# A wide source for accumulating DMAs, and a power moved ahead of an issue, in a fused attention and feed-forward kernel

## The chip, the cores and the metric

The kernel runs on one core of a Trainium2 chip. The metric is device time of one execution in microseconds (us). Three timed executions of the kernel before gave 280.08 to 280.77 us, with a median of 280.61 us. A core has five engines with a queue of instructions each: TensorE (PE in the profile, its weight loads PEld), VectorE (DVE), ScalarE (ACT), GpSimd (POOL) and SyncE (SP). A queue runs in order, and the engines meet through semaphores. DMA transfers are issued from a queue and carried by 16 DMA engines.

## What is computed

Input `x` and context `c` have 128 sequences of 64 rows with 128 features, in float32, which makes 8192 rows. Cut to what matters:

```
x  = x + xattn(layernorm(x), c, c)        # cross attention block
x  = x + ffn(layernorm(x))                # fp8-quantised linear layer

xattn(q, k, v):
    f   = (v - softmax(-sid(q, k) / sqrt(D)) @ v) @ W_diff.T + b_diff + q
    h   = layernorm(f, ln_g, ln_b)
    out = gelu(h @ W1.T + b1) @ W2.T + b2 + f
    return layernorm(out, ln_g, ln_b)
ffn(x):
    return e4m3(x) @ e4m3(Wf).T + bf
```

`b2` and `bf` are rows of 128 numbers that are added to every row of the data. They are the two bias rows of this case.

## The kernel before

The 8192 rows lie on 128 partitions as 64 tiles of 128 features. Four tiles make a chunk of 512 columns, 2 KB in a partition, and there are 16 chunks. Each engine's program is written out by hand and has three stages. In each, `run_steps` runs a function `phase1`, `phase2` or `phase3` once a step n, and in a step an engine works on several chunks: `at(lag)` is chunk n - lag. The order on a queue is the order of the code, and semaphores carry the dependences.

- Stage 1 loads x and the context, normalises x and takes tanh of both sides.
- Stage 2 does the attention. Its result f stands in the buffer `F` (DVE, L696). At the end of the stage, DVE scales chunk 0 to h (`take_h`, L665), centres the row `b2_r` (`centre_row`: L553, L555, L557, which subtract the row's mean) and signals `rows_ready`. Both stand in the step in which `k = at(2)` is chunk 14. Chunk 15 follows a step later.
- Stage 3 does the rest for all chunks. PE transposes h (L909), and ACT and DVE split the transposed chunk into an upper part `hTh` (L455) and a lower part `hTl` (L769). PE multiplies with W1 (L879 to L881) only when both parts of the chunk are there, ACT takes gelu (L517), and PE multiplies with W2 (L889). DVE adds that to F (`output`, L715), ACT squares it, and GpSimd adds epsilon and takes the power -0.5 (L383, L385). DVE makes x1 from it (`residual`, L722 and L727), its statistics (L755, L586 to L601), GpSimd takes the power of x1's variance (L394, signal `x1_rstd`), and DVE normalises x1 to fp8 (`xq`, L760). PE transposes (L913) and multiplies with Wf (L928), ACT copies out (L540, L543), DVE adds to F (`result`, L734), and SP stores the chunk (L293).

The bias rows are not added by an engine. GpSimd issues DMAs that read a row and add it to F in place (`accum_op=ALU.add`): b2 to F of chunk n (L378, once h has been made of it), and bf to F of chunk n - 4 (L389, once xq has been made of it). `output` waits for the first (`b2_added`) and `result` for the second (`bf_added`). Each DMA moves 256 KB. Its source is a row of 128 numbers that is read four times over (`over_tiles`), so source and destination are described as 128 partitions x 4 tiles x 128 numbers.

The order of a step on GpSimd in stage 3 is: b2 DMA of chunk n, the two operations for chunk n - 2, bf DMA of chunk n - 4, power for chunk n - 3. `TQ`, 16 chunks wide, holds tanh of the left side until stage 2 has read it. In stage 3, its first 8 chunk widths are the gelu buffer `hid_c`. `HB` is 4 and `C` is 512.

Of the kernel before, what the change touches and what calls it, by code (L numbers as in the profile page):

```python
# [10 lines left out]
ALU = mybir.AluOpType  # L11
# [21 lines left out]
def wait(eng, sem, count):  # L33

    if isinstance(count, int) and count <= 0:
        return
    eng.wait_ge(sem, count)


def is_chunk(k, n):  # L40

    return isinstance(k.n, int) and k.n == n
# [8 lines left out]
def xattn_ffn_kernel(nc, x, ctx_in, W_diff, b_diff, ln_g, ln_b, W1, b1, W2, b2, Wf, bf, out):  # L51
# [18 lines left out]
    HB = HID // P  # L70
# [3 lines left out]
    C = G * D  # L74
    NC = T // G
# [6 lines left out]
    with ExitStack() as ctx:  # L82
        def sb(name, shape, dt=F32):
            return ctx.enter_context(nc.sbuf_tensor(name, shape, dt))

        def sem(name):
            return ctx.enter_context(nc.semaphore(name))
# [6 lines left out]
        TQ = TQK[:, 0:T * D]  # L94
        TK = TQK[:, T * D:2 * T * D]
        F = sb("F", [P, T * D])
# [29 lines left out]
        bd_r, b2_r, g_r, b_r, bf_r = (rows[:, i * D:(i + 1) * D] for i in range(5))  # L126
# [26 lines left out]


        hid_c = TQ[:, 0:2 * HB * C]
        h_c = q_c
        xq_c = ctx_c[:, 0:C // 2].bitcast(F8)
        xqT_c = ctx_c[:, C:2 * C].bitcast(BF16)
# [14 lines left out]
        def chunk(t, k, width=C):  # L173
            return t[:, bass.ds(k.n * width, width)] if not isinstance(k.n, int) else t[:, k.n * width:(k.n + 1) * width]

        def buf(t, k, width=C):
            return t[:, k.buf * width:(k.buf + 1) * width]
# [14 lines left out]
        def tiles(ap):  # L192
            return ap.rearrange("p (t d) -> p t d", d=D)
# [10 lines left out]
        def over_tiles(row):  # L204
            return row.unsqueeze(1).broadcast_to([P, G, D])
# [4 lines left out]
        def pv_chunk(k):  # L210
# [8 lines left out]
        row_step, bd_ready, b1_ready = sem("row_step"), sem("bd_ready"), sem("b1_ready")  # L219
        br_in, sel_step, sel_ready, hl_step, bd_hl_ready = (  # L220
            sem("br_in"), sem("sel_step"), sem("sel_ready"), sem("hl_step"), sem("bd_hl_ready"))
        rows_ready, wd_ps, wd_sb, w_ps, w_sb = (
            sem("rows_ready"), sem("wd_ps"), sem("wd_sb"), sem("w_ps"), sem("w_sb"))
# [3 lines left out]
        b2_added = [sem(f"b2_added{i}") for i in range(3)]  # L227
        bf_added = [sem(f"bf_added{i}") for i in range(3)]
# [24 lines left out]
        xq_ready, xqT_ps, xqT_sb, ff_ps, r16_ready, y_ready = (  # L253
            sem("xq_ready"), sem("xqT_ps"), sem("xqT_sb"), sem("ff_ps"), sem("r16_ready"), sem("y_ready"))
# [46 lines left out]
        def _(pool):  # L301
# [72 lines left out]
            def phase3(at):  # L374
                k = at(0)
                if k.live:
                    pool.wait_ge(h_ready, k.n + 1)
                    pool.dma_start(tiles(chunk(F, k)), over_tiles(b2_r), accum_op=ALU.add).then_inc(b2_added[k.n % 3], 16)  # L378
                k = at(2)
                if k.live:  # L380
                    pool.wait_ge(ovar_ready, k.n + 1)
                    wait(pool, xn_ready, k.n - 1)
                    pool.tensor_tensor(buf(ovar, k, G), buf(sso, k, G), eps_c[:, 0:G], ALU.add).then_inc(oeps_ready, 1)  # L383
                    pool.wait_ge(oeps_ready, k.n + 1)
                    pool.tensor_tensor(buf(orstd, k, G), buf(ovar, k, G), pow_c[:, 0:G], ALU.pow).then_inc(orstd_ready, 1)  # L385
                k = at(4)
                if k.live:
                    pool.wait_ge(xq_ready, k.n + 1)
                    pool.dma_start(tiles(chunk(F, k)), over_tiles(bf_r), accum_op=ALU.add).then_inc(bf_added[k.n % 3], 16)  # L389
                k = at(3)  # L390
                if k.live:
                    pool.wait_ge(x1_var, k.n + 1)
                    wait(pool, xq_ready, k.n - 1)
                    pool.tensor_tensor(buf(xrstd, k, G), buf(xvar, k, G), pow_c[:, 0:G], ALU.pow).then_inc(x1_rstd, 1)  # L394


            late = slice(EARLY * G, NC * G)
# [151 lines left out]
        def _(dve):  # L549
            def centre_row(row, steps_before):  # L550

                n = steps_before
                dve.tensor_reduce(row_mean[:, :], row, AX.X, ALU.add).then_inc(row_step, 1)  # L553
                dve.wait_ge(row_step, n + 1)
                dve.tensor_scalar(row_mean[:, :], row_mean[:, :], 1.0 / D, None, ALU.mult).then_inc(row_step, 1)  # L555
                dve.wait_ge(row_step, n + 2)
                return dve.tensor_scalar(row, row, row_mean[:, :], None, ALU.subtract)  # L557
# [110 lines left out]
            def phase2(at):  # L668
                k = at(0)
                if k.live:  # L670
                    dve.wait_ge(kpart, k.n + 1)
                    for i in range(G):
                        last = dve.scalar_tensor_tensor(out=tile(diff_c, k, i), in0=all_tile(TQ, k, i),  # L673
                                                        scalar=per_tile(GAINQ, k, i, 1),
                                                        in1=tile(diff_c, k, i), op0=ALU.mult, op1=ALU.add)
                    last.then_inc(diff_ready, 1)
                    dve.wait_ge(ln_ready, k.n + 1)
                    if is_chunk(k, 0):
                        dve.wait_ge(lratio, 1)
                    for i in range(G):  # L680
                        last = dve.scalar_tensor_tensor(out=ln_tile(1, k, i), in0=ln_tile(0, k, i),  # L681
                                                        scalar=per_tile(LRATIO, k, i, 1), in1=ln_tile(1, k, i),
                                                        op0=ALU.add, op1=ALU.subtract)
                    last.then_inc(lr_ready, 1)
                k = at(2)
                if k.live:
                    dve.wait_ge(ep_ps, k.n + 1)
                    for hb in range(2):
                        o = k.buf * G + 2 * hb
                        last = dve.reciprocal(nrden[:, o:o + 2],  # L690
                                              EP_B[k.buf][hb][:, :].rearrange("p (t w) -> p t w", w=EPW)[:, :, D])
                    last.then_inc(rden, 1)
                    dve.wait_ge(rden, k.n + 1)
                    for i in range(G):
                        ep = EP_B[k.buf][i // 2][:, (i % 2) * EPW:(i % 2) * EPW + D]
                        last = dve.scalar_tensor_tensor(out=all_tile(F, k, i), in0=ep,  # L696
                                                        scalar=nrden[:, k.buf * G + i:k.buf * G + i + 1],
                                                        in1=all_tile(F, k, i), op0=ALU.mult, op1=ALU.add)
                    last.then_inc(f_ready, 1)
                if is_chunk(k, NC - 2):  # L700
                    dve.wait_ge(frstd, 1)
                    take_h(Chunk(0, 0, 0, NC))

                    dve.wait_ge(rows_in, 16 * 3)
                    centre_row(b2_r, 2).then_inc(rows_ready, 1)

            dve.wait_ge(pq_ready, NC)
            run_steps(dve, NC, 2, phase2)
# [249 lines left out]
```

## Time and profile before

| | us |
|---|---|
| median of three timed executions | 280.61 |
| profiled execution, its own time | 280.14 |
| span of the profiled execution, first to last instruction | 278.16 |
| stage 3: PE's first L879 to the end of the span | 139.95 to 278.16 |
| of it, PE's work up to its last W2 product | 139.95 to 257.60 |
| of it, the tail behind that | 257.60 to 278.16 |

Times in a row count from the start of the span. The profiled execution's own time is 1.98 us longer than its span. Busy time of an engine in a window, the time at which an instruction starts and how long it runs, and the idle time in front of it with the engine that ended it, are all read from one profiled execution.

### The profile page before, as it was taken

To read this page: it belongs to the slowest core of one execution; us is meant where nothing else is said; L and a number is where in the kernel's file an instruction comes from. 1 tells how busy PE (TensorE), PEld (TensorE's weight loads), DVE (VectorE), ACT (ScalarE), POOL (GpSimd) and SP (SyncE) were. 2 spreads that over 40 slices of the span, in tenths; PEclk is the share of its full clock that TensorE was granted. 3 is DMA by queue.
4 is the path that set the end of the run, shared out by engine and by line. 5 is a ranking of instruction groups with operands and counts; after the bars stand their busy time and mean duration, and the time that the engine had idled before them with its cause. 6 is when DMAs were issued, how large, how long until landed. Compare 5 with 4: busy or idle time off the path is not lost.

```text
span 278.2 us, 5345 instructions
## 1 busy us (share of the span) xinstructions
PE 214.7 (77%) x1511; PEld 186.8 (67%) x1511; DVE 230.7 (83%) x860; ACT 211.6 (76%) x747; POOL 161.1 (58%) x172
## 2 busy tenths in 40 slices
PE   2668556661798778877589999999999999999230
PEld 1556444451687667765579999999999999998110
DVE  2779999989799999999832778888888988889961
ACT  4599999995599999999776665777777777777520
POOL 2476766667566545658064357666677776665540
PEclk9998999985599999999999999999999999999855
DMA  5855555500000000000019336687777777774677
GB/s 148 243 162 153 176 157 157 160 4 1 1 0 0 2 0 5 0 0 0 2 16 101 38 39 78 75 114 110 104 105 102 108 91 103 99 100 77 123 107 148
DMA packets 44765, 22.30 MB, mean 80 GB/s; under 512 B 2240, under 2 KB 44608, under 8 KB 44736
## 3 DMA queue, kind: packets, MB, share of 16 engines
q0 software_dynamic: 16896, 8.39, 26.6%
q1 hardware_dynamic: 27408, 13.38, 17.7%
q10 hardware_dynamic: 432, 0.20, 0.4%
q8 instruction: 12, 0.20, 0.3%
q14 instruction: 17, 0.14, 0.1%
HBM read 9.37 MB, written 4.19 MB: 49 GB/s over the span
## 4 chain that ended last, share of the span: by engine, by line
PE 43%; DVE 27%; ACT 16%; DMA 6%; issue 3%; POOL 3%; SPq 0%; DVEq 0%; POOLq 0%; ACTq 0%
PE bank L889 20%; DVE q_c L673 9%; DVE LN_c L681 6%; DVE F L696 6%; PE bank L879 5%; ACT TQK L421 5%; PE bank L880 5%; PE bank L881 5%; ACT TQK L437 5%; DMA LN_c<-in_ctx_dram 5%; PE bank L909 2%; ACT PV L432 2%; ACT vT_c L426 2%; DMA F<-rows 2%; PE bank L802 1%
## 5 line engine op out<-in xcount | busy, mean ns | idle before, releaser
L889 PE MATMUL bank<-W2T,TQK 128*128 128x128 f32 x512 | 68.0, 279 | 0.0
L889 PEld LDWEIGHTS bank<-W2T,TQK 128*128 128x128 f32 x512 | 64.5, 191 | 4.1
L517 ACT ACTIVATE TQK<-bank,b1c 128x512 f32<-128x512 f32 x64 | 43.9, 687 | 24.5 <-PE bank L881 24.4
L340 POOL TENSOR_TENSOR q_c<-TQK,GAINK 128x512 f32<-128x512 f32 x16 | 19.6, 1225 | 23.8 <-PE bank L854 23.3
L879 PE MATMUL bank<-hTh,W1h 128*128 128x512 f32 x64 | 29.2, 456 | 1.7 <-DVE hTl L769 1.7
L319 POOL TENSOR_TENSOR xrstd<-xvar,pow_c 128x4 f32<-128x4 f32 x16 | 16.8, 1051 | 22.1 <-DVE xvar L601 22.1
L383 POOL TENSOR_TENSOR ovar<-sso,eps_c 128x4 f32<-128x4 f32 x16 | 3.1, 192 | 44.6 <-ACT TQK L531 44.6
L673 DVE SCALAR_TENSOR_TENSOR q_c<-TQK,GAINQ,q_c 128x128 f32<-128x128 f32 x64 | 26.9, 480 | 2.1 <-POOL q_c L343 2.0
L880 PE MATMUL bank<-hTl,W1h 128*128 128x512 f32 x64 | 25.4, 396 | 0.0
L881 PE MATMUL bank<-hTh,W1l 128*128 128x512 f32 x64 | 25.2, 394 | 0.0
L715 DVE TENSOR_TENSOR F<-bank,F 128x512 f32<-128x512 f32 x16 | 11.1, 691 | 16.9 <-PE bank L889 13.2
L793 PE MATMUL bank<-ident,LN_c 128*128 128x128 f32 x64 | 12.0, 317 | 16.2 <-DMA LN_c<-in_ctx_dram 16.1
L394 POOL TENSOR_TENSOR xrstd<-xvar,pow_c 128x4 f32<-128x4 f32 x16 | 24.3, 1519 | 0.0
L389 POOL DMA_DIRECT2D F<-rows x16 | 21.1, 1321 | 4.1 <-DVE LN_c L760 4.1
L802 PE MATMUL bank<-WdT,vT_c 128*128 128x128 f32 x128 | 19.7, 302 | 4.7 <-ACT vT_c L426 4.4
L802 PEld LDWEIGHTS bank<-WdT,vT_c 128*128 128x128 f32 x128 | 17.2, 209 | 7.1 <-ACT vT_c L426 7.1
L378 POOL DMA_DIRECT2D F<-rows x16 | 22.0, 1471 | 0.0
L793 PEld LDWEIGHTS bank<-ident,LN_c 128*128 128x128 f32 x64 | 8.0, 160 | 20.7 <-DMA LN_c<-in_ctx_dram 20.5
L325 POOL TENSOR_TENSOR X<-X,rows 128x512 f32<-128x512 f32 x16 | 20.3, 1269 | 2.0 <-DVE F L650 2.0
L421 ACT ACTIVATE TQK<-LN_c 128x128 f32<-128x128 f32 x64 | 19.2, 325 | 2.8 <-DMA LN_c<-in_ctx_dram 2.8
L543 ACT ACTIVATE LN_c<-bank 128x512 f16<-128x512 f32 x16 | 9.6, 597 | 14.4 <-PE bank L928 14.4
L854 PE MATMUL bank<-ident,q_c 128*128 128x128 f32 x64 | 11.3, 303 | 11.8 <-DVE q_c L673 11.7
(121 smaller groups left out, 659.3 us busy)
## 6 DMA issues: line engine op xcount, KB each, us to landing
F<-rows POOLq DMA_DIRECT2D x32, 256.0 KB, 5.1
LN_c<-in_ctx_dram SPq DMA_DIRECT2D x16, 256.0 KB, 3.0
X<-in_x_dram SPq DMA_DIRECT2D x16, 256.0 KB, 3.4
out_dram<-F SPq DMA_DIRECT2D x16, 256.0 KB, 4.2
LN_c<-in_L_xattn_W_dram SPq DMA_DIRECT2D x1, 256.0 KB, 6.3
lT_c<-in_L_xattn_W_dram SPq DMA_DIRECT2D x1, 256.0 KB, 4.7
E_c<-in_L_xattn_W_diff_dram ACTq DMA_DIRECT2D x1, 64.0 KB, 2.7
rows<-in_L_xattn_b_diff_dram ACTq DMA_DIRECT2D x1, 64.0 KB, 4.6
```

The costliest lines, as they stand in the source:

```text
L325: pool.tensor_tensor(tiles(chunk(X, k)), tiles(chunk(X, k)), over_tiles(b_r), ALU.add).then_inc(xb_ready, 1)
L378: pool.dma_start(tiles(chunk(F, k)), over_tiles(b2_r), accum_op=ALU.add).then_inc(b2_added[k.n % 3], 16)
L389: pool.dma_start(tiles(chunk(F, k)), over_tiles(bf_r), accum_op=ALU.add).then_inc(bf_added[k.n % 3], 16)
L394: pool.tensor_tensor(buf(xrstd, k, G), buf(xvar, k, G), pow_c[:, 0:G], ALU.pow).then_inc(x1_rstd, 1)
L421: last = act.activation(all_tile(TK, k, i), tile(ctx_c, k, i), ACT.Tanh, accum_out=per_tile(SUMK, k, i, 1))
L517: act.activation(buf(hid_c, m, HB * C)[:, j * C:(j + 1) * C], M1_B[j % 2][:, :], ACT.Gelu, bias=b1c[:, j:j + 1]).then_inc(gelu_ready, 1)
L673: last = dve.scalar_tensor_tensor(out=tile(diff_c, k, i), in0=all_tile(TQ, k, i), scalar=per_tile(GAINQ, k, i, 1), in1=tile(diff_c, k, i), ...
L802: last = pe.matmul(P_B[k.n % 3][:, i * D:(i + 1) * D], tile(vT_c, k, i), WdT[:, :], start=(i == 0), stop=False, skip_group_check=True)
L879: pe.matmul(ps, w_hi, buf(hTh, m), start=True, stop=False)
L880: pe.matmul(ps, w_hi, buf(hTl, m), start=False, stop=False)
L881: pe.matmul(ps, w_lo, buf(hTh, m), start=False, stop=True).then_inc(m1_ps, 1)
L889: last = pe.matmul(M2_B[m.buf][:, i * D:(i + 1) * D], buf(hid_c, m, HB * C)[:, j * C + i * D:j * C + (i + 1) * D], W2T[:, j * D:(j + 1) * ...
```

## The change

Two chunk-wide columns of TQ behind the gelu buffer, the 9th and 10th chunk widths, get the names `b2_wide` and `bf_wide`. DVE fills each with four copies of its row: two new copy instructions of 128 x 512. Both sit behind `centre_row`, and this whole block moves from the step of chunk 14 to the step of chunk 15. `rows_ready` is signalled by the last copy. The accumulating DMAs read `b2_wide` and `bf_wide`, so that both sides are 128 partitions x 512 numbers in one run. On GpSimd, the power of x1 (chunk n - 3) comes ahead of the bf DMA (chunk n - 4).

```diff
+        b2_wide, bf_wide = (TQ[:, i * C:(i + 1) * C] for i in (2 * HB, 2 * HB + 1))
...
-                    pool.dma_start(tiles(chunk(F, k)), over_tiles(b2_r), accum_op=ALU.add).then_inc(b2_added[k.n % 3], 16)
+                    pool.dma_start(chunk(F, k), b2_wide, accum_op=ALU.add).then_inc(b2_added[k.n % 3], 16)
...
-                k = at(4)
-                if k.live:
-                    pool.wait_ge(xq_ready, k.n + 1)
-                    pool.dma_start(tiles(chunk(F, k)), over_tiles(bf_r), accum_op=ALU.add).then_inc(bf_added[k.n % 3], 16)
                 k = at(3)
                 if k.live:
                     pool.wait_ge(x1_var, k.n + 1)
                     wait(pool, xq_ready, k.n - 1)
                     pool.tensor_tensor(buf(xrstd, k, G), buf(xvar, k, G), pow_c[:, 0:G], ALU.pow).then_inc(x1_rstd, 1)
+                k = at(4)
+                if k.live:
+                    pool.wait_ge(xq_ready, k.n + 1)
+                    pool.dma_start(chunk(F, k), bf_wide, accum_op=ALU.add).then_inc(bf_added[k.n % 3], 16)
...
                 if is_chunk(k, NC - 2):
                     dve.wait_ge(frstd, 1)
                     take_h(Chunk(0, 0, 0, NC))
-
+                if is_chunk(k, NC - 1):
                     dve.wait_ge(rows_in, 16 * 3)
-                    centre_row(b2_r, 2).then_inc(rows_ready, 1)
+                    centre_row(b2_r, 2).then_inc(row_step, 1)
+                    dve.wait_ge(row_step, 5)
+                    dve.tensor_copy(tiles(b2_wide), over_tiles(b2_r))
+                    dve.tensor_copy(tiles(bf_wide), over_tiles(bf_r)).then_inc(rows_ready, 1)
```

DVE at the end of stage 2 and the first steps of stage 3, before (line numbers of the kernel before; `ep_ps` is PE's attention product of a chunk, L837, and `hi_ready` is `hTh`):

```order
L665 TENSOR_TENSOR q_c<-F,HALFK 128x512 [waits frstd]
L553 TENSOR_REDUCE row_mean<-rows 128x1 [waits rows_in]
L555 TENSOR_SCALAR row_mean<-row_mean 128x1 [waits row_step]
L557 TENSOR_SCALAR rows<-rows,row_mean 128x128 [waits row_step]
L690 RECIPROCAL nrden<-bank 128x2 [waits ep_ps]
L690 RECIPROCAL nrden<-bank 128x2
L696 SCALAR_TENSOR_TENSOR F<-bank,nrden,F 128x128 [waits rden]
L696 SCALAR_TENSOR_TENSOR F<-bank,nrden,F 128x128 x3
L769 TENSOR_TENSOR hTl<-bank,hTh 128x512 [waits hi_ready,xb_ready]
```

The same place now (the changed kernel's line numbers are higher by 1 to 4):

```order
L666 TENSOR_TENSOR q_c<-F,HALFK 128x512 [waits frstd]
L691 RECIPROCAL nrden<-bank 128x2 [waits ep_ps]
L691 RECIPROCAL nrden<-bank 128x2
L697 SCALAR_TENSOR_TENSOR F<-bank,nrden,F 128x128 [waits rden]
L697 SCALAR_TENSOR_TENSOR F<-bank,nrden,F 128x128 x3
L554 TENSOR_REDUCE row_mean<-rows 128x1 [waits rows_in]
L556 TENSOR_SCALAR row_mean<-row_mean 128x1 [waits row_step]
L558 TENSOR_SCALAR rows<-rows,row_mean 128x128 [waits row_step]
L708 COPY TQK<-rows 128x512 [waits row_step]
L709 COPY TQK<-rows 128x512
L773 TENSOR_TENSOR hTl<-bank,hTh 128x512 [waits hi_ready,xb_ready]
```

The three row instructions moved behind the last chunk's F, two copies came behind them, and all five stand directly ahead of the lower part of chunk 0, for which PE's first W1 product waits.

GpSimd at the very end of the program, before:

```order
L385 TENSOR_TENSOR orstd<-ovar,pow_c 128x4 [waits oeps_ready]
L389 DMA F<-rows 128x4x128 [waits xq_ready]
L394 TENSOR_TENSOR xrstd<-xvar,pow_c 128x4 [waits xq_ready,x1_var]
L389 DMA F<-rows 128x4x128 [waits xq_ready]
L394 TENSOR_TENSOR xrstd<-xvar,pow_c 128x4 [waits xq_ready,x1_var]
L389 DMA F<-rows 128x4x128 [waits xq_ready]
```

And now:

```order
L386 TENSOR_TENSOR orstd<-ovar,pow_c 128x4 [waits oeps_ready]
L391 TENSOR_TENSOR xrstd<-xvar,pow_c 128x4 [waits xq_ready,x1_var]
L395 DMA F<-TQK 128x512 [waits xq_ready]
L391 TENSOR_TENSOR xrstd<-xvar,pow_c 128x4 [waits xq_ready,x1_var]
L395 DMA F<-TQK 128x512 [waits xq_ready] x2
```

The power of chunk 14 and that of chunk 15 each stand ahead of a DMA now (bf of chunks 13 and 14), the DMA of chunk 15 is last as before, and the DMAs have the form 128x512.

## Rows read from the trace of the kernel before

**Rows 1.** Windows: from:to, length, PE, PEld, DVE, ACT, POOL busy, PE clock, DMA, GB/s.
```profile
141.97:257.44 115.47, 115.47 (x848) 104.82 (x847) 93.54 (x322) 79.63 (x222) 72.02 (x74) 1.00 0.67 88
```
**Rows 2.** Timeline of DVE, end of stage 2: start, length, line, [idle before].
```profile
136.54 0.28 DVE L553 TENSOR_REDUCE row_mean<-rows 128x1 f32<-128x128 f32 x1
...
137.04 0.29 DVE L557 TENSOR_SCALAR rows<-rows,row_mean 128x128 f32<-128x128 f32 x1
...
138.08 1.13 DVE L696 SCALAR_TENSOR_TENSOR F<-bank,nrden,F 128x128 f32<-128x128 f32 x4
139.12 0.68 DVE L769 TENSOR_TENSOR hTl<-bank,hTh 128x512 fp32r<-128x512 f32 x1
139.72 0.69 DVE L665 TENSOR_TENSOR q_c<-F,HALFK 128x512 f32<-128x512 f32 x1
```
**Rows 3.** Timeline of PE at the same place.
```profile
137.60 0.60 PE L909 MATMUL bank<-ident,q_c 128*128 128x128 f32 x4
139.95 0.47 PE L879 MATMUL bank<-hTh,W1h 128*128 128x512 f32 x1 [1.75 <-DVE hTl L769]
```
**Rows 4.** DVE's groups by shape: count, busy us, mean ns, idle before.
```profile
L564 DVE CAST bd_hl<-rows 128x128 fp32r<-128x128 f32 x1 | 0.2, 227 | 0.0
```
**Rows 5.** Timeline of POOL where stage 3 begins.
```profile
141.53 1.67 POOL L401 TENSOR_TENSOR HALFK<-NRATIO,pow_c 128x8 f32<-128x8 f32 x1
```
**Rows 6.** Timeline of PE in stage 1, around an idle stretch.
```profile
15.90 1.06 PE L802 MATMUL bank<-WdT,vT_c 128*128 128x128 f32 x8
16.71 0.48 PE L811 MATMUL bank<-bd_hl,sel 128*128 128x512 f32 x1
19.71 1.12 PE L793 MATMUL bank<-ident,LN_c 128*128 128x128 f32 x4 [2.51 <-DMA LN_c<-in_ctx_dram]
20.62 1.92 PE L802 MATMUL bank<-WdT,vT_c 128*128 128x128 f32 x8
22.19 0.77 PE L811 MATMUL bank<-bd_hl,sel 128*128 128x512 f32 x1
22.76 0.70 PE L793 MATMUL bank<-ident,LN_c 128*128 128x128 f32 x4
```
**Rows 7.** Windows there, with the columns of rows 1.
```profile
19.00:20.00 1.00, 0.29 (x2) 0.29 (x3) 0.06 (x1) 1.00 (x6) 1.00 (x2) 0.77 0.61 179
22.50:23.50 1.00, 1.00 (x8) 0.82 (x7) 1.00 (x5) 0.93 (x4) 0.83 (x1) 0.77 0.34 101
```
**Rows 8.** Timeline of POOL in the tail.
```profile
261.24 1.32 POOL L389 DMA_DIRECT2D F<-rows  x1
262.10 1.55 POOL L394 TENSOR_TENSOR xrstd<-xvar,pow_c 128x4 f32<-128x4 f32 x1
265.92 1.33 POOL L389 DMA_DIRECT2D F<-rows  x1 [2.27 <-DVE LN_c L760]
266.75 1.57 POOL L394 TENSOR_TENSOR xrstd<-xvar,pow_c 128x4 f32<-128x4 f32 x1
270.16 1.35 POOL L389 DMA_DIRECT2D F<-rows  x1 [1.84 <-DVE LN_c L760]
```
**Rows 9.** Timeline of DVE in the tail.
```profile
263.73 0.87 DVE L755 BATCH_NORM_STATS2 xstat<-F 128x6 f32<-128x128 f32 x4 [0.23 <-POOL xrstd L394]
...
266.15 0.16 DVE L601 TENSOR_TENSOR xvar<-xgap,xmv 128x4 f32<-128x4 f32 x1
...
268.43 1.11 DVE L760 TENSOR_SCALAR LN_c<-F,xmv,xrstd 128x128 fp8e4<-128x128 f32 x4 [1.50 <-POOL xrstd L394]
```
**Rows 10.** The chain that ended last, in order of time: start, length, what.
```profile
270.16 4.51 DMA F<-rows
```
**Rows 11.** DMA queues: packets, MB, share of 16 engines' span.
```profile
q0 software_dynamic: 16896, 8.39, 26.6%
q1 hardware_dynamic: 27408, 13.38, 17.7%
```
**Rows 12.** Timeline of ACT in the tail: the last copy out of PSUM.
```profile
271.54 0.60 ACT L543 ACTIVATE LN_c<-bank 128x512 f16<-128x512 f32 x1 [0.70 <-PE bank L928]
```

## The prediction

> **What bounds the kernel now.** I read the windows first, then the timelines at the two ends of stage 3, then the chain that ended last. From 141.97 to 257.44 us, PE is busy for all of the 115.47 us at full clock [rows 1]. So nothing that GpSimd, DVE or a DMA does inside this stretch can shorten it, and nothing may delay it unseen: whatever moves PE's start moves everything behind by the same. The ends are where time can go. At the front, PE's first W1 product starts at 139.95, 1.75 us after PE's last transposes ended (137.60 + 0.60), and DVE's lower part of chunk 0 released it [rows 3]. DVE made that part at 139.12, straight behind the last chunk's F, with no gap [rows 2]. So DVE's queue in front of L769 is on the path. In the tail, PE is no longer the bound. The path there runs through GpSimd and DVE in turn: a power on GpSimd, xq on DVE, then the last bf DMA, which takes 4.51 us from issue to landing [rows 8 to 10].
>
> **Part 1: the row block moves in front of L769 and gets two copies.** Before, the three row instructions ran from 136.54 to 137.33 [rows 2], in a place where DVE would otherwise have waited for PE. Leaving that place gives nothing back. Now they stand between L696 and L769. Their own length is 137.33 - 136.54 = 0.79 us, and a wait for the centred row before the first copy costs 0.04. The copies have no row of their own shape. A DVE instruction of 512 columns that handles one column at a time lasts 0.68 and lets the next one start 0.60 later (139.12 to 139.72) [rows 2]. The nearest in kind is the cast of 128 columns between two SBUF tensors in 0.227 us [rows 4]; L557 takes 0.29 for as many columns. From L557 to L769, 384 more columns cost 0.39, or 1.0 ns each. The cast saves 0.06 us, half of what 128 columns cost, so I read it as two columns at a time. A copy of 512 columns is then 0.227 + 384 x 0.5 ns = 0.42, and 0.35 to the next start. Bounds for both copies: 0.70 and 1.20; I take 0.70, from the row nearest in kind. Sum: 0.79 + 0.04 + 0.70 = **1.53 us** later for L769 and PE (2.0 at most). GpSimd waits for the copies too, but its queue gets to its first b2 DMA only behind L401, which ends at 143.20 [rows 5], so that wait costs nothing.
>
> **Part 2: PE's clock.** PE's idle stretch ahead of L879 grows from 1.75 to 3.28 us. At 1.75 us the clock stayed at 2.4 GHz [rows 1, 3]. In stage 1, PE stood idle for 2.51 us, and the granted clock reads 0.77 in the slice from 19.0 to 20.0 and again in that from 22.5 to 23.5 [rows 6, 7]: it fell to 1.2 GHz while PE idled and came back after some 3 us of work. The new stretch is longer than the one that cost the clock, and a shorter idle time lies in front of it, so I expect the fall. Its price is the same work at both levels: L802 1.92 against 1.06, L811 0.77 against 0.48, L793 1.12 against 0.70 [rows 6], together 0.86 + 0.29 + 0.42 = **1.57 us**. It is nothing if the clock stays, and perhaps 2.5 if it stays low for 2 us more than there, since work at half the clock loses half of its time. Once PE works, it is dense, so all of this reaches the end of its work: 1.53 + 1.57 = 3.1 us.
>
> **Part 3: the power ahead of the issue.** Times here are those of before. Power 14 no longer stands behind an issue of 1.32 us [rows 8], so DVE's statistics of chunk 15 no longer wait the 0.23 us for it [rows 9]; x1's own sum holds them, so some 0.1 is won. Power 15 waited for the issue of bf 14 to end at 267.24, though its variance was there at 266.31. It then ended at 268.32 and xq started at 268.43 [rows 8, 9]. Now it starts 0.1 behind the variance, at about 266.3, and ends at 267.35. xq and the issue of bf 15 follow 1.0 us earlier: **-1.0 us**. The reordering adds a wait: each bf issue now stands behind a power that waits for x1's variance of the next chunk, and the next step's b2 issue stands behind both. In the dense stretch that is hidden by PE's work, since `result` comes two steps later; without that cover it would cost up to a power's 1.05 us per step. In the tail, bf 14 starts at 267.35 instead of 265.92, and DVE needs it only for the result ahead of the last one.
>
> **Part 4: longer runs in the DMAs.** The new form has 128 runs of 2 KB where there were 512 of 512 B. No row shows an accumulating DMA of this form, so I bound it. The issue holds GpSimd for 1.35 us [rows 8]. The 32 DMAs kept the 16 engines for 26.6% of the span [rows 11], so 0.266 x 278.2 / 32 = 2.31 us each, and a packet of 512 B took 1184 / 16896 = 70 ns, against 0.177 x 16 x 278.2 / 27408 = 29 ns for a plain one. If bytes decide, nothing is saved, and the two last transfers, now issued 1.7 us apart instead of 4.2, may get in each other's way for 0.5. If the number of runs decides, three quarters go: 1.0 + 1.7 = 2.7. Then the next in line is late: r16 of chunk 15 is there 2.60 us after xq (269.54 to 272.14) [rows 9, 12], and with xq 1.0 earlier that is 271.14, so the saving behind the power ends at 274.7 - 271.1 = 3.6 in all, 2.6 from the DMA. Accumulating packets cost more than twice the plain ones, which I read as a cost per packet as well as per byte, so I take half of each as going with the runs: 0.5 of the issue and 0.9 of the transfer, **-1.4 us** (-2.6 to +0.5). In the dense stretch the shorter transfers give nothing, since PE waits for none of them.
>
> The Trainium skill speaks against this part: its page "DMA: Bandwidth & Descriptors", section "Why small descriptors are slow (HBM only)", says that transfers between SBUF and SBUF do not suffer from small descriptors. The 70 ns against 29 ns above neither bear it out nor refute it, as one queue adds and the other copies. By it, part 4 would be 0 and the sum +2.1.
>
> **The sum** is 1.53 + 1.57 - 1.0 - 1.4 = +0.7 us on the profiled execution's own 280.14, or 280.84. That execution is 0.47 below the median of the runs (280.61), so the forecast is 281.3.
>
> **The rivals.**
> - *The clock stays up* (22%). The kernel's long idle stretch then costs 1.53 alone, and the sum is -0.87: 279.7. For it: the fall needs more than one idle stretch of any length, as the 1.75 us show. Against it: 2.51 us were enough.
> - *Bytes decide, and the landing doesn't shorten* (20%); this is the side of slower. The last bf DMA still needs 4.5 us, and only the power's 1.0 us stands against 3.1 at the front: +2.1, or 282.7, and up to 283.2 if the last two transfers collide. It decides as soon as part 4 gives less than 0.5. It is also what the skill's rule would give. For it: the same bytes pass the same 16 engines. Against it: packet cost.
> - *The number of runs decides* (13%). The last result then waits for ACT's r16 and not for the DMA, and the sum is 3.1 - 3.6 = -0.5: 280.1.
> - That the change does not do what it says is nearly excluded for the form: the order shows 128x512 from one tensor. If the generator cuts the runs to 512 B again, it is the second rival.
>
> **How the numbers follow.** The forecast has 45%. A measurement of this kernel can tell about 0.3% from no change, 0.84 us here, so 279.8 and 281.45 are the bounds. Faster: half of the first rival (0.11), a third of the third (0.04) and a tail of the forecast where the DMA saves more (0.05), together 0.20. Slower: nearly all of the second rival (0.19) and the part of the forecast with a longer low clock, slower copies or a smaller saving (0.19), together 0.38. The rest, 0.42, is no change. The range goes from 279.4 (clock up, DMA somewhat better than half) to 283.2 (second rival with its collision).
>
> **What would show it.** Part 1: the lower part of chunk 0 starts about 1.5 us later behind the last F, the copies last about 0.42 each, and PE's idle time ahead of its first W1 product reads about 3.3. Part 2: the granted clock reads 0.5 for some slices behind that; if it stays 1.0, the first rival holds. Part 3: in the tail, a power starts 0.1 behind its variance, and the issue of bf 15 comes 1 us earlier, counted from PE's last W2 product. Part 4: the accumulating queue has about 144 packets a DMA instead of 528, an issue of about 0.85 us, and 3.1 us from the last issue to the landing. The prediction is wrong if PE's work behind the front gets idle time of its own, or if the tail ends on another wait than the last bf DMA.

## The result and the profile after

The changed kernel takes 281.74 us (median of 22 executions, 280.44 to 282.94), and the kernel before 280.61 us in as many executions beside it. The ratio is 1.0041 with a 95% interval of 1.0026 to 1.0056: slower by 1.1 us. The profiled execution of the changed kernel has a time of its own of 281.62 us and a span of 279.6 us, against 280.14 and 278.16.

I read the two traces side by side at three marks: the end of PE's transposes of chunk 0, the end of PE's last W2 product, and the end of the span.

| us | before | after | difference |
|---|---|---|---|
| start to the end of chunk 0's transposes | 138.20 | 138.00 | -0.20 |
| from there to the end of the last W2 product | 119.40 | 122.33 | +2.93 |
| tail behind that | 20.56 | 19.27 | -1.29 |
| span | 278.16 | 279.6 | +1.44 |

The front. This is DVE's timeline of the changed kernel at the end of stage 2 (start, length, line). It answers to [rows 2]:

```profile
137.88 1.13 DVE L697 SCALAR_TENSOR_TENSOR F<-bank,nrden,F 128x128 f32<-128x128 f32 x4
138.92 0.28 DVE L554 TENSOR_REDUCE row_mean<-rows 128x1 f32<-128x128 f32 x1
...
139.42 0.29 DVE L558 TENSOR_SCALAR rows<-rows,row_mean 128x128 f32<-128x128 f32 x1
139.74 0.43 DVE L708 COPY TQK<-rows 128x512 f32<-128x512 f32 x1
140.08 0.42 DVE L709 COPY TQK<-rows 128x512 f32<-128x512 f32 x1
140.42 0.68 DVE L773 TENSOR_TENSOR hTl<-bank,hTh 128x512 fp32r<-128x512 f32 x1
```

The lower part of chunk 0 used to start straight behind the last F. Now the row block stands between them, from 138.92 to 140.42, or 1.50 us. PE's timeline there, and its last W2 products (answers to [rows 3]):

```profile
137.40 0.60 PE L913 MATMUL bank<-ident,q_c 128*128 128x128 f32 x4
141.25 0.47 PE L883 MATMUL bank<-hTh,W1h 128*128 128x512 f32 x1 [3.24 <-DVE hTl L773]
...
142.20 0.63 PE L883 MATMUL bank<-hTh,W1h 128*128 128x512 f32 x1
...
145.99 0.39 PE L884 MATMUL bank<-hTl,W1h 128*128 128x512 f32 x1
...
258.23 2.10 PE L893 MATMUL bank<-W2T,TQK 128*128 128x128 f32 x16
```

PE's idle stretch has grown from 1.75 to 3.24 us. Behind it, a product of one shape (128x512) takes 0.63 us at 142.20 and 0.39 at 145.99. The granted clock tells why (windows with the columns of [rows 1]; the clock is third from the end):

```profile
141.50:142.00 0.50, 0.50 (x3) 0.41 (x3) 0.20 (x1) 0.00 (x0) 0.42 (x2) 0.79 0.00 0
142.00:142.50 0.50, 0.50 (x2) 0.40 (x2) 0.00 (x0) 0.06 (x1) 0.50 (x1) 0.50 0.00 0
...
145.00:145.50 0.50, 0.50 (x5) 0.50 (x5) 0.08 (x1) 0.39 (x1) 0.46 (x1) 0.80 0.87 147
146.00:260.33 114.33, 114.33 (x841) 103.83 (x840) 92.99 (x322) 78.55 (x219) 61.00 (x71) 1.00 0.46 88
```

It falls to 1.2 GHz between 141.5 and 142.0, when PE is at work again, and is back at 2.4 GHz between 145.0 and 145.5. From then on PE is busy in every microsecond up to its last W2 product, as before the change.

The tail. GpSimd's timeline (answers to [rows 8]), DVE's ([rows 9]) and the last piece of the chain ([rows 10]):

```profile
269.03 1.41 POOL L391 TENSOR_TENSOR xrstd<-xvar,pow_c 128x4 f32<-128x4 f32 x1 [2.84 <-DVE xvar L602]
270.41 0.90 POOL L395 DMA_DIRECT2D F<-TQK  x1
271.96 0.86 POOL L395 DMA_DIRECT2D F<-TQK  x1 [0.65 <-DVE LN_c L764]
```

```profile
268.77 0.16 DVE L602 TENSOR_TENSOR xvar<-xgap,xmv 128x4 f32<-128x4 f32 x1
...
270.55 1.11 DVE L764 TENSOR_SCALAR LN_c<-F,xmv,xrstd 128x128 fp8e4<-128x128 f32 x4 [1.00 <-POOL xrstd L391]
...
276.22 0.69 DVE L738 TENSOR_TENSOR F<-LN_c,F 128x512 f32<-128x512 f16 x1 [1.29 <-DMA F<-TQK]
```

```profile
271.96 4.16 DMA F<-TQK
```

Counted from the end of the last W2 product (257.60 before, 260.33 after), the tail's 1.29 us come from the first four stretches of this table:

| us | before | after | difference |
|---|---|---|---|
| last W2 product to x1's last variance | 8.71 | 8.60 | -0.11 |
| variance to the start of xq (waits for the power) | 2.12 | 1.62 | -0.50 |
| start of xq to the last bf issue | 1.73 | 1.41 | -0.32 |
| last bf issue to its landing | 4.51 | 4.16 | -0.35 |
| landing to the end of the span | 3.49 | 3.48 | 0 |

The accumulating queue itself (answer to [rows 11]: packets, MB, share of 16 engines' span), and how long the bf DMAs of L395 took to land:

```profile
q0 software_dynamic: 4608, 8.39, 17.7%
```

```profile
DMA to landing us min/median/max: 3.3/3.4/4.2
```

A DMA has 4608 / 32 = 144 packets instead of 528 and keeps the 16 engines for 0.177 x 279.6 / 32 = 1.55 us instead of 2.31. The median landing is 3.4 us. But the one landing on which the end rests is the slowest of its line: 4.16.

### The profile page after: what moved, and what is told of

It reads as the page before. It is cut to its first block, busy times and chain, and to the rows that moved or that the text cites. A ratio compares the mean times of both kernels' runs of the same rounds, so it can differ in the third digit from the quotient of the medians.

```text
span 279.6 us, 5347 instructions
## 1 busy us (share of the span) xinstructions
PE 215.8 (77%) x1511; PEld 187.8 (67%) x1511; DVE 231.5 (83%) x862; ACT 211.9 (76%) x747; POOL 153.1 (55%) x172
## 3 DMA queue, kind: packets, MB, share of 16 engines
q0 software_dynamic: 4608, 8.39, 17.7%
## 4 chain that ended last, share of the span: by engine, by line
PE 42%; DVE 30%; ACT 18%; DMA 4%; issue 2%; POOL 2%; SPq 0%; DVEq 0%; POOLq 0%
PE bank L893 20%; DVE q_c L674 9%; ACT TQK L422 6%; DVE LN_c L682 6%; ACT TQK L438 6%; DVE F L697 6%; PE bank L883 5%; PE bank L884 5%; PE bank L885 5%; DMA LN_c<-in_ctx_dram 3%; ACT PV L433 3%; PE bank L913 2%; ACT vT_c L427 2%; DMA F<-TQK 1%; DVE F L726 1%
## 5 line engine op out<-in xcount | busy, mean ns | idle before, releaser
L341 POOL TENSOR_TENSOR q_c<-TQK,GAINK 128x512 f32<-128x512 f32 x16 | 19.6, 1226 | 24.0 <-PE bank L858 23.4
L320 POOL TENSOR_TENSOR xrstd<-xvar,pow_c 128x4 f32<-128x4 f32 x16 | 16.8, 1051 | 21.8 <-DVE xvar L602 21.8
L391 POOL TENSOR_TENSOR xrstd<-xvar,pow_c 128x4 f32<-128x4 f32 x16 | 21.8, 1365 | 7.9 <-DVE xvar L602 7.9
L806 PE MATMUL bank<-WdT,vT_c 128*128 128x128 f32 x128 | 19.6, 301 | 3.7 <-ACT vT_c L427 3.5
L422 ACT ACTIVATE TQK<-LN_c 128x128 f32<-128x128 f32 x64 | 19.5, 344 | 2.7 <-DMA LN_c<-in_ctx_dram 2.7
L438 ACT ACTIVATE TQK<-F 128x128 f32<-128x128 f32 x64 | 19.7, 356 | 0.8 <-DVE F L651 0.8
L682 DVE SCALAR_TENSOR_TENSOR LN_c<-LN_c,LRATIO 128x128 f32<-128x128 f32 x64 | 19.7, 366 | 0.0
```

What stands on the lines that cost most here:

```text
L422: last = act.activation(all_tile(TK, k, i), tile(ctx_c, k, i), ACT.Tanh, accum_out=per_tile(SUMK, k, i, 1))
L438: last = act.activation(all_tile(TQ, k, i), all_tile(F, k, i), ACT.Tanh, accum_out=per_tile(SUMQ, k, i, 1))
L806: last = pe.matmul(P_B[k.n % 3][:, i * D:(i + 1) * D], tile(vT_c, k, i), WdT[:, :], start=(i == 0), stop=False, skip_group_check=True)
```

## The experiments

Each kernel ran beside the kernel before on the same chip. "Dense part" and "tail" are the second and third row of the first table. Lengths of the tail carry the rounding of the span to 0.1 us. The idle times, lengths and landings are those of one profiled execution of each kernel, and the ratio comes from its timed executions.

| kernel | idle time ahead of PE's first W1 product | dense part | tail | last landing | ratio to before, 95% interval |
|---|---|---|---|---|---|
| before | 1.75 | 119.40 | 20.6 | 4.51 | 1 |
| after | 3.24 | 122.33 | 19.3 | 4.16 | 1.0041 (1.0026 to 1.0056) |
| e1_front_only | 3.25 | 120.76 | 20.4 | 4.41 | 1.0075 (1.0044 to 1.0106) |
| e2_power_only | 1.74 | 119.29 | 21.7 | 6.13 | 1.0013 (0.9995 to 1.0030) |
| e3_wide_old_order | 3.24 | 122.40 | 19.5 | 4.32 | 1.0043 (1.0023 to 1.0062) |
| e6_warm_front | 3.64 | 121.17 | 19.6 | 4.46 | 1.0029 (1.0007 to 1.0052) |
| e6b_warm_front_early | 3.25 | 120.76 | 19.4 | 4.22 | 1.0014 (0.9986 to 1.0042) |
| e4_gpsimd_copies | 1.74 | 119.40 | 19.8 | 4.66 | 0.9989 (0.9963 to 1.0015) |
| e5_gpsimd_copies_old_order | 1.74 | 119.29 | 19.6 | 4.30 | 0.9953 (0.9923 to 0.9983) |
| e9_block_at_old_place | 1.97 | 119.49 | 19.5 | 4.27 | 0.9979 (0.9948 to 1.0010) |
| e7_stores_held | 3.25 | 122.38 | 19.7 | 3.37 | one execution, no ratio |
| e8_stores_held_new_order | 3.24 | 122.43 | 19.6 | 3.38 | one execution, no ratio |

The idle time of the two e6 kernels counts from the end of the transposes; part of it is filled with added work, as told there.

### The three parts of the change one at a time

**e1: the front alone.** The DMAs read the rows again, and GpSimd has its old order. DVE's block and copies stay where the change puts them. The diff is against the changed kernel and shows the DMA lines alone; the bf DMA also stands ahead of the power again:

```diff
-                    pool.dma_start(chunk(F, k), b2_wide, accum_op=ALU.add).then_inc(b2_added[k.n % 3], 16)
+                    pool.dma_start(tiles(chunk(F, k)), over_tiles(b2_r), accum_op=ALU.add).then_inc(b2_added[k.n % 3], 16)
...
-                    pool.dma_start(chunk(F, k), bf_wide, accum_op=ALU.add).then_inc(bf_added[k.n % 3], 16)
+                    pool.dma_start(tiles(chunk(F, k)), over_tiles(bf_r), accum_op=ALU.add).then_inc(bf_added[k.n % 3], 16)
```

> The late row block and the two copies on VectorE alone: the DMAs keep the narrow source of before and GpSimd keeps its old order. Theory (front costs 1.5 us of queue plus 1.4 us of low clock, and nothing of it is given back in the tail): +2.9 us against before, 283.5 us, TensorE idle 3.24 us ahead of its first W1 product, tail of 20.6 us from the last W2 product to the end of the span as before. Rival (the dense stretch hides part of the front): +1.5 us or less.

It is the slowest of all: +0.75%, or 2.1 us, less than the +2.9 expected. The idle stretch is the one of the changed kernel, but in this profiled execution the clock did not fall. PE's timeline, and a window just behind the idle stretch (columns of [rows 1]):

```profile
143.37 0.47 PE L883 MATMUL bank<-hTh,W1h 128*128 128x512 f32 x1 [3.25 <-DVE hTl L773]
143.68 0.40 PE L884 MATMUL bank<-hTl,W1h 128*128 128x512 f32 x1
```

```profile
143.60:144.10 0.50, 0.50 (x3) 0.41 (x3) 0.22 (x1) 0.00 (x0) 0.42 (x2) 1.00 0.00 0
```

So the block and the clock can be told apart. With the clock up, the dense part is 120.76 - 119.40 = 1.36 us longer than before (1.47 against the shortest dense part in the table with the old front, 119.29). In the changed kernel it is another 122.33 - 120.76 = 1.57 us longer, and that is the low clock; by e3, e7 and e8 it is 1.62 to 1.67. Five kernels have this idle stretch and nothing to fill it (after, e1, e3, e7, e8), and they run the same code up to there. Of their profiled executions, one of each, four show the low clock and one doesn't. The times of e1 fit either: 1.36 us of 281.4 would be +0.5%, with the low clock in all executions 2.93 us or +1.0%, and the interval of the ratio (0.44% to 1.06%) holds both. How often the low clock comes is not shown.

**e2: the power alone.** The kernel before, with the power ahead of the bf DMA.

```diff
-                k = at(4)
...
-                    pool.dma_start(tiles(chunk(F, k)), over_tiles(bf_r), accum_op=ALU.add).then_inc(bf_added[k.n % 3], 16)
                 k = at(3)
...
                     pool.tensor_tensor(buf(xrstd, k, G), buf(xvar, k, G), pow_c[:, 0:G], ALU.pow).then_inc(x1_rstd, 1)
+                k = at(4)
...
+                    pool.dma_start(tiles(chunk(F, k)), over_tiles(bf_r), accum_op=ALU.add).then_inc(bf_added[k.n % 3], 16)
```

> Only GpSimd's new order, on the kernel before: power of x1 ahead of the bf issue, narrow source, row block at its old place. Theory (power wins 0.9 us, and the two last accumulating DMAs, now issued 1.7 us apart, cost each other something): the bf issue of chunk 15 comes 0.9 us earlier, its landing takes 5 us or more instead of 4.5, so -0.4 us or about no change. Rival (the DMAs do not meet): landing stays at 4.5 and the time falls by 0.9 us to 279.7.

No gain: 1.0013. GpSimd's timeline in the tail, and the chain's last piece:

```profile
268.16 1.32 POOL L394 DMA_DIRECT2D F<-rows  x1
270.15 1.30 POOL L394 DMA_DIRECT2D F<-rows  x1 [0.67 <-DVE LN_c L760]
```

```profile
270.15 6.13 DMA F<-rows
```

Counted from the last W2 product, the last issue is 0.50 us earlier than before (12.06 against 12.56). But the two last bf DMAs are now issued 1.99 us apart, where it was 4.24 [rows 8], and the last one needs 6.13 us to land instead of 4.51. In the profile the tail is 1.1 us longer for it. The times show less than that, +0.4 us with an interval from -0.1 to +0.8, so this landing probably takes less than 6.13 in most executions. With the old source, the new order gives its gain back at the next wait. Whether the other bf DMA or the stores beside it stretch this landing isn't shown, since no run holds the stores with the old source.

**e3: the wide source alone.** The changed kernel, with the bf DMA ahead of the power again.

```diff
+                k = at(4)
...
+                    pool.dma_start(chunk(F, k), bf_wide, accum_op=ALU.add).then_inc(bf_added[k.n % 3], 16)
                 k = at(3)
...
                     pool.tensor_tensor(buf(xrstd, k, G), buf(xvar, k, G), pow_c[:, 0:G], ALU.pow).then_inc(x1_rstd, 1)
-                k = at(4)
...
-                    pool.dma_start(chunk(F, k), bf_wide, accum_op=ALU.add).then_inc(bf_added[k.n % 3], 16)
```

> The changed kernel with GpSimd's old order (bf issue ahead of the power), wide source kept. Theory (collision of the two last DMAs eats the gain of the wide source): power 15 ends at the same time as in the changed kernel, since the issue of 0.9 us fits in front of it, the bf DMA of chunk 14 goes out 1.5 us or more earlier, the last landing falls from 4.16 to about 3.5 us, and the time is 0.6 us less than the changed kernel's, 281.1. Rival (4.2 us is what a wide DMA takes in the tail): landing stays 4.2 and the time is that of the changed kernel or up to 1 us more.

The ratio is that of the changed kernel, 1.0043, and the last issue comes 11.73 us behind the last W2 product, against 11.63 in the new order and 12.56 before. DVE's and GpSimd's timelines, and the end of the chain:

```profile
269.84 0.16 DVE L602 TENSOR_TENSOR xvar<-xgap,xmv 128x4 f32<-128x4 f32 x1
271.71 1.11 DVE L764 TENSOR_SCALAR LN_c<-F,xmv,xrstd 128x128 fp8e4<-128x128 f32 x4 [1.09 <-POOL xrstd L395]
```

```profile
269.61 0.92 POOL L390 DMA_DIRECT2D F<-TQK  x1 [2.44 <-DVE LN_c L764]
270.25 1.35 POOL L395 TENSOR_TENSOR xrstd<-xvar,pow_c 128x4 f32<-128x4 f32 x1
273.12 0.92 POOL L390 DMA_DIRECT2D F<-TQK  x1 [1.52 <-DVE LN_c L764]
```

```profile
273.12 4.32 DMA F<-TQK
```

From the variance to xq it takes 271.71 - 270.00 = 1.71 us here, 1.62 in the new order and 2.12 before. So once the issue is short, having the power behind it costs 0.1 us: the wide source alone had brought almost all of the earlier issue. From xq's end to the issue it takes 273.12 - 272.82 = 0.30 us, as in the changed kernel (271.96 - 271.66). With the old source it was 270.16 - 269.54 = 0.62, and in e2 as much. The form of the DMA, then, decides not only how long the issue lasts but also how soon it starts; why, the trace doesn't show.

This run also decides against my first reading of the landing. I had put the 4.16 us down to the bf DMA issued 1.55 us ahead of it. Here the two are 3.51 us apart, and the landing takes 4.32.

### What stretches the last landing

**e7: e3, with the stores of chunks 13 and 14 held back until the last bf DMA has landed.**

```diff
                 wait(sp, y_ready, k.n + 1)
+                if k.n in (NC - 3, NC - 2):
+                    sp.wait_ge(bf_added[(NC - 1) % 3], 16 * ((NC - 1) // 3 + 1))
```

> The kernel of e3_wide_old_order with the stores of chunks 13 and 14 held on SyncE until the last bf DMA has landed, so that this DMA has the DMA engines to itself. Theory (the last landing of 4.2 to 4.3 us instead of 3.4 is the two stores beside it): landing 3.3 to 3.4 us. Rival (last in a row or clock of the tail: it takes 4.3 us anyway): landing 4.2 us or more. The end of the kernel comes later in either case, since three stores queue behind each other.

**e8: the same on the changed kernel, in the new order.**

> The changed kernel (new order on GpSimd, the two last bf DMAs 1.55 us apart) with the stores of chunks 13 and 14 held until the last bf DMA has landed. Theory (beside the stores the two accumulating DMAs meet as well): last landing between 3.4 and 4.2 us, 3.8 or so. Rival (1.55 us apart is enough, and the stores are the whole of it): 3.4 us.

The last pieces of the two chains, e7 first:

```profile
272.33 3.37 DMA F<-TQK
```

```profile
273.44 3.38 DMA F<-TQK
```

With no store beside it, the last bf DMA lands after 3.37 and 3.38 us, in either order, while the seven profiled kernels with the wide source and their stores in place need 4.16 to 4.66. So the stores make the whole of the difference to 4.32 (0.95 us) and 4.16 (0.78 us), and a second bf DMA issued 1.55 us earlier makes none. The DMA engines show it too. Windows of the changed kernel from 1.54 us behind its last issue on (the last two columns are the DMA engines' busy share and GB/s; a share of about 1 or more is read as full):

```profile
273.50:274.00 0.50, 0.12 (x2) 0.00 (x0) 0.00 (x0) 0.34 (x1) 0.00 (x0) 0.50 1.03 293
274.00:274.50 0.50, 0.00 (x0) 0.00 (x0) 0.27 (x1) 0.26 (x1) 0.00 (x0) 0.50 1.15 265
274.50:275.00 0.50, 0.00 (x0) 0.00 (x0) 0.42 (x1) 0.00 (x0) 0.00 (x0) 0.50 1.10 191
275.00:275.50 0.50, 0.00 (x0) 0.00 (x0) 0.00 (x0) 0.00 (x0) 0.00 (x0) 0.50 1.14 196
```

And of e8, from 1.56 us behind its last issue on:

```profile
275.00:275.50 0.50, 0.11 (x1) 0.00 (x0) 0.00 (x0) 0.36 (x1) 0.00 (x0) 0.50 1.10 193
275.50:276.00 0.50, 0.00 (x0) 0.00 (x0) 0.42 (x1) 0.24 (x1) 0.00 (x0) 0.50 1.12 197
276.00:276.50 0.50, 0.00 (x0) 0.00 (x0) 0.27 (x1) 0.00 (x0) 0.00 (x0) 0.50 0.68 111
```

The engines are full in both, up to the end of the transfer. In the changed kernel a store runs ahead of and among the accumulating packets (293 and 265 GB/s, against 191 to 197 without one), and they are done later for it. In the kernel before, windows from 1.34 us behind its last issue (270.16) on:

```profile
271.50:272.00 0.50, 0.00 (x0) 0.00 (x0) 0.30 (x1) 0.46 (x1) 0.01 (x1) 0.50 0.98 266
...
272.50:273.00 0.50, 0.00 (x0) 0.00 (x0) 0.00 (x0) 0.00 (x0) 0.00 (x0) 0.50 1.28 140
...
274.00:274.50 0.50, 0.00 (x0) 0.00 (x0) 0.00 (x0) 0.00 (x0) 0.00 (x0) 0.50 1.02 265
```

There the store of chunk 13 ran (266 GB/s) while the old DMA had yet to start. The transfer then had the engines to itself (140 to 152 GB/s from 272.5 to 274.0), and the next store met only its end. The records of the DMA packets in the traces say the same. The first data packet of the last bf DMA comes 2.00 us behind its issue in the kernel before, and 1.89 is the least that a DMA of the old form shows in the tails of that kernel and e2. With the wide source it comes after 1.49 in e7 and 1.53 in e8, but after 2.12 in e3 and 2.02 in the changed kernel. So the store that fell into the old DMA's start-up holds back the wide one, which would start sooner, by 0.5 to 0.6 us, and the other 0.3 us go inside the transfer.

Held stores are no better kernel, since they then run at the end: the tails of e7 and e8 are 19.7 and 19.6 us.

### The clock, and the front without its cost

**e6 and e6b: the changed kernel with 24 transposes of the identity on PE in the idle stretch**, into a PSUM bank that nothing reads. In e6 they stand behind PE's wait for the last F, in e6b ahead of it.

```diff
                         if is_chunk(m, 0) and j == 0:
+                            for i in range(24):
+                                pe.transpose(bank[7][:, (i % 4) * D:(i % 4 + 1) * D], ident[:, :], ident[:, :])
                             pe.wait_ge(f_ready, NC)
```

> The changed kernel with 24 transposes of the identity into an unused PSUM bank in the idle stretch of TensorE ahead of its first W1 product, about 2.7 us of work that nothing reads. Theory (the clock falls because TensorE idles): the granted clock stays at 1.0 through 138 to 150 us, the first W1 product still starts 1.5 us late, and the time falls by 1.4 us to 280.3. Rival (the slow products behind the gap have another cause, or the added work delays the first product): no gain, 281.7 or more.

> As e6_warm_front, with the 24 transposes ahead of TensorE's wait for the last F, so that they run from the end of the chunk-0 transposes and end before the first W1 product is ready to start. Theory (the clock falls in most executions because TensorE idles 3.24 us there): first W1 product 3.25 us behind the transposes as in the changed kernel, clock at full speed, last W2 product 120.8 us behind them instead of 122.3, and 1.0 to 1.4 us less than the changed kernel, about +0.1 us against before. Rival (the clock has little to do with the time): as the changed kernel, +1.1 us.

e6 was badly placed: its transposes began only 1.05 us into the stretch and ran into the first product's time, 0.4 us of it. Less that 0.4, its dense part of 121.17 us is that of e6b, but its time says nothing on the clock alone. The diff shows e6b; its PE:

```profile
138.47 2.78 PE L877 MATMUL bank<-ident 128*128 128x128 f32 x24
141.88 0.47 PE L885 MATMUL bank<-hTh,W1h 128*128 128x512 f32 x1 [0.62 <-DVE hTl L773]
```

The first product comes as late as in the changed kernel, 3.25 us behind the transposes of chunk 0, but PE stood idle for only 0.62 us of it, the clock stayed up, and the dense part is 120.76 us, to the hundredth that of e1. The ratio falls from 1.0041 to 1.0014. The intervals overlap, so the times alone don't prove the gain; the dense part does so for the profiled execution.

**e4 and e5: the copies on GpSimd.** `centre_row` stays where it was in the kernel before, and GpSimd makes the copies at a place where it waits for ACT anyway. e4 has the new order of power and bf DMA, e5 the old one.

```diff
+            pool.wait_ge(rows_ready, 1)
+            pool.tensor_copy(tiles(b2_wide), over_tiles(b2_r))
+            pool.tensor_copy(tiles(bf_wide), over_tiles(bf_r)).then_inc(wide_ready, 1)
+
             late = slice(EARLY * G, NC * G)
...
-            pool.wait_ge(rows_ready, 1)
+            pool.wait_ge(wide_ready, 1)
             run_steps(pool, NC, 4, phase3)
```

> The changed kernel, but the row is centred at its old place on VectorE (step of chunk 14) and GpSimd makes the two copies in its own idle 9.3 us ahead of stage 3. Theory (the front is 1.5 us of queue plus the clock, all of it from the row block ahead of the lower part of chunk 0): the lower part stands behind the last F with no gap again, TensorE idles 1.75 us there, the clock stays up, and only the tail's gain of 1.3 us is left: 1.3 us faster than before (ratio 0.9955). Rival (the wide source or GpSimd's order costs something in the dense stretch): no faster than before.

> As e4_gpsimd_copies, with GpSimd's old order (bf issue ahead of the power). Theory (with a short issue the two orders end the last power at nearly the same time): -1.1 us against before, within 0.4 us of e4. Rival (the order matters by itself): e4 is faster than this by 0.9 us.

e5's GpSimd and PE:

```profile
137.74 0.61 POOL L399 COPY TQK<-rows 128x512 f32<-128x512 f32 x1 [5.45 <-DVE rows L562]
138.30 0.61 POOL L400 COPY TQK<-rows 128x512 f32<-128x512 f32 x1
141.60 0.20 POOL L404 TENSOR_TENSOR NRATIO<-NRATIO,eps_c 128x8 f32<-128x8 f32 x1 [2.69 <-ACT TQK L498]
```

```profile
140.29 0.47 PE L884 MATMUL bank<-hTh,W1h 128*128 128x512 f32 x1 [1.74 <-DVE hTl L774]
```

GpSimd waits 2.69 us more for ACT behind its copies, so they cost nothing, and PE's idle stretch is the old one. e5 is faster than both kernels: 280.07 us against 281.07 for the kernel before beside it, a ratio of 0.9953 (0.9923 to 0.9983). By the profile it should be: the same dense part and a tail 1.0 us shorter. e4 differs from it in the order alone and is 0.9989 (0.9963 to 1.0015). Its last landing took 4.66 us against 4.30. Whether the new order really costs something with the wide source stays open: the two intervals overlap.

**e9: e3 with the whole block back in the step of chunk 14, ahead of the last chunk's F.**

```diff
-                if is_chunk(k, NC - 1):
                     dve.wait_ge(rows_in, 16 * 3)
```

> The kernel of e3_wide_old_order with the whole row block, copies included, back in VectorE's step of chunk 14, where VectorE then waits for TensorE. The copies end at about 138.0 on the clock of the kernel before, against 137.8 where the reciprocal of chunk 15 starts. Theory (the front's cost is the place, not the copies): the reciprocal and all behind it come 0.2 to 0.3 us later, the first W1 product 1.75 us behind the end of the last F's work as before, TensorE's idle time about 2.0 us, the clock stays up, tail 19.6 us: about -0.8 us against before. Rival (two copies cost 0.7 us wherever they stand on VectorE, or the clock falls already at 2.0 us): no faster than before.

DVE and PE:

```profile
138.44 0.42 DVE L708 COPY TQK<-rows 128x512 f32<-128x512 f32 x1
138.77 0.23 DVE L691 RECIPROCAL nrden<-bank 128x2 f32<-128x2 f32 x2
```

```profile
140.91 0.47 PE L882 MATMUL bank<-hTh,W1h 128*128 128x512 f32 x1 [1.97 <-DVE hTl L772]
```

The reciprocal starts behind the copies without a wait, so they fill the time in which DVE waited for PE and exceed it a little: the stretch is 1.97 us, 0.22 more than before. The ratio is 0.9979 (0.9948 to 1.0010): not shown to be faster than before, but faster than e3, with its interval of 1.0023 to 1.0062, which differs in the place of the block alone.

## Why the prediction was right, and where it was not

It forecast 281.3 us with a range from 279.4 to 283.2, and the median is 281.74. The time is in the range and near the forecast; of the three signs it gave most to "within 0.3%", and the kernel is slower by 0.41%. The sum was +0.7 us, and the profiled executions differ by 1.48. The tail gave back 1.29 us where parts 3 and 4 had promised 2.4. That the median still lies only 0.44 us from the forecast is in part luck. The steps one by one:

**Part 1 held.** Forecast: 1.53 us, with copies of 0.42 each, 0.35 apart. Measured: 1.50, with copies of 0.43 and 0.42 us, 0.34 apart. The reading of the cast as two columns at a time [rows 4] gave the right price for a shape that no row had. Of the 1.50 us, 1.36 to 1.47 reach the end of the dense part (e1). e4, e5 and e9 confirm the place as the cause: with the centring at its old place and the copies elsewhere, PE's idle stretch grows by 0 to 0.2 us.

**Part 2 held in the profiled execution, but it is a matter of chance.** The price was taken from the same work at both levels in stage 1 [rows 6], 1.57 us, and it is 1.57 us here (1.62 to 1.67 in e3, e7 and e8). But e1 has the same idle stretch and kept the clock, as the first rival had it. So forecast and rival are both right, each in a part of the profiled executions. What decides between them isn't settled.

**Part 3 was about half wrong.** The power does start 0.10 us behind its variance, and the last issue comes 0.93 us earlier, close to the forecast 1.0. Its reason is not the one given. xq follows its variance 0.50 us sooner, not 1.0, mainly because the power takes 1.41 us where I had taken 1.05. The forecast also let it start at 266.3, at the variance itself (266.31), where 0.1 behind it is 266.4. Another 0.32 comes from the wide form's quicker start. And e3 shows that the short issue alone brings most of it: 0.83 us, where the new order alone brings 0.50 (e2) and both together 0.93. I added part 3 and part 4 as if they were independent. The first takes the power out from behind an issue, and the second shortens that issue, so with the wide source there is only 0.1 us left for the new order.

**Part 4 is the term that was mis-sized**, and with it the choice between "no change" and "slower". Forecast: an issue of 0.85 us, 144 packets a DMA, a transfer of about 1.44 us, and 3.1 us from issue to landing. Measured: 0.86, 144, 1.55, and 4.16. The DMA itself was read about right: without stores beside it, it lands after 3.37 us, 1.14 less than the 4.51 of before and 0.8 less than the quickest bf DMA of the old form (4.2). What failed is the step from the DMA to the tail: it took for granted that the last transfer would have the engines to itself as far as the old one had. With the stores of the tail beside it, 0.35 us are left of the 1.4 (e7, e8), or 0.67 with the quicker start of the issue, which the forecast did not have. I had priced a collision with the other bf DMA, as a part of the second rival, and that is the one that does not happen with the wide source. The second rival's result, slower with a landing that hardly shortens, is nearest to what came, though its time, 282.7, is not, and its mechanism is another: bytes alone do not decide, since 1.55 us stand against 2.31 for the same bytes.

On the page of the Trainium skill that spoke against part 4 ("DMA: Bandwidth & Descriptors", section "Why small descriptors are slow (HBM only)"): the trace disagrees with it for this kind of transfer. The accumulating DMAs from SBUF to SBUF kept the engines for 2.31 us in 512 B packets and for 1.55 us in longer ones, and their quickest landing went from 4.2 us to 3.3. By that rule both would have stayed. The source changed together with the packets, from one row read four times to 512 numbers in a line, and no run tells the two apart.

**The sum by what was measured:** +2.93 for parts 1 and 2, -0.50 for part 3, -0.32 and -0.35 for part 4, and -0.11 ahead of the variance. That makes +1.65, and stage 2 ended 0.20 earlier in this execution: +1.45, the difference of the spans but for rounding (1.44 in the table). Over all executions the difference is 1.1 us. A low clock in most of them and not in all would give that, but the end of stage 2 moves by up to 2.1 us from one execution to another (138.00 to 140.13 with the same code), so it isn't shown.

## What to carry to other kernels

Setup work for a later stage belongs where its engine waits anyway, or on an engine that does: the row block with its two copies cost 1.4 us, or 2.9 with the low clock, in front of the first product of a dense stretch, and nothing with the centring in VectorE's idle time and the copies in GpSimd's. A DMA that becomes shorter at the end of a kernel is worth what the other transfers of that moment leave of it, so price it beside the stores that run then. Two edits that attack one wait from both sides are to be priced one after the other and not added.

## What the runs showed of the hardware that was not expected

- A PE idle stretch of 3.24 to 3.25 us cost the clock in four of five profiled executions, with the same code up to there: 1.57 to 1.67 us, or nothing.
- The power of 128x4 on GpSimd has no single price. In the changed kernel it takes 1.05 us in the mean in stage 1 (L320) and 1.37 in stage 3 (L391), and 1.41 for the last one, each time mostly behind a wait for DVE. In the kernel before, the last one ended 1.07 us behind the issue in front of it (from 267.25 to 268.32 in [rows 8]). What decides isn't shown. Here, taking the issue away in front of it brought 0.5 us and not the 0.94 from the variance (266.31) to the end of that issue.

```profile
L320 POOL TENSOR_TENSOR xrstd<-xvar,pow_c 128x4 f32<-128x4 f32 x16 | 16.8, 1051 | 21.8 <-DVE xvar L602 21.8
L391 POOL TENSOR_TENSOR xrstd<-xvar,pow_c 128x4 f32<-128x4 f32 x16 | 21.8, 1365 | 7.9 <-DVE xvar L602 7.9
```

- The end of chunk 0's transposes, before which after and e1 have the same code, came at 138.00 us in one and at 140.13 in the other profiled execution. Whether the spread of the times (2.5 us between the quickest and the slowest execution of the changed kernel) arises there, no run tested.
